# 64 tokens as the stationary side of the attention products, in two column tiles in place of 32 in four

## What was changed

In `attend` the stationary side takes the 64 tokens of a chunk at once. The loop over four column tiles of 32 tokens becomes one over two column tiles of 64, at columns 0 and 64; the moving sides, the places in `B` and the order of accumulation are the same. The state products of a call go from 16 matmuls to 8, the value products from 64 to 32.

```diff
-                        for t in range(4):
-                            n, i = 2 * m + t // 2, t % 2
-                            tok = n * P + HC * cp + 32 * i
+                        for np_ in range(2):
+                            n = 2 * m + np_
+                            tok = n * P + HC * cp
                             at = (cp * H + 8 * g) * D1
-                            mm(B[32 * t:32 * t + 32, at:at + 8 * D1], feat[:, a % 2, 0, g, tok:tok + 32],
+                            mm(B[HC * np_:HC * (np_ + 1), at:at + 8 * D1], feat[:, a % 2, 0, g, tok:tok + HC],
                                st[:, 2 * n + cp, g, :], start=(cp == 0 and g == 0), stop=False,
-                               tile_position=(0, 32 * t), skip_group_check=True)
+                               tile_position=(0, HC * np_), skip_group_check=True)
                 for head in range(H):
                     g, row, e = head // 8, head % 8 // 2, head % 2
-                    for t in range(4):
-                        np_, i = t // 2, t % 2
-                        at = 256 * np_ + P * g + HC * e + 32 * i
-                        last = mm(B[32 * t:32 * t + 32, 0:2 * H * D1].rearrange("p (c h k) -> p c h k", c=2, h=H)[:, :, head, :],
-                                  pw[:, m, row, at:at + 32], vbd[:, a % 2, 2 * m + np_, head, :].rearrange("p (c k) -> p c k", c=2),
-                                  start=False, stop=(head == H - 1), tile_position=(0, 32 * t), skip_group_check=True)
+                    for np_ in range(2):
+                        at = 256 * np_ + P * g + HC * e
+                        last = mm(B[HC * np_:HC * (np_ + 1), 0:2 * H * D1].rearrange("p (c h k) -> p c h k", c=2, h=H)[:, :, head, :],
+                                  pw[:, m, row, at:at + HC], vbd[:, a % 2, 2 * m + np_, head, :].rearrange("p (c k) -> p c k", c=2),
+                                  start=False, stop=(head == H - 1), tile_position=(0, HC * np_), skip_group_check=True)
```

## What the kernel has to compute

```python
kv = jnp.einsum('bhclm,bhcld->bhcmd', Kc, Vc)
ksum = Kc.sum(axis=3)
kv_pre = jnp.cumsum(kv, axis=2) - kv
ks_pre = jnp.cumsum(ksum, axis=2) - ksum
scores = jnp.einsum('bhcim,bhcjm->bhcij', Qc, Kc)
scores = jnp.where(mask, scores, 0.0)
num = jnp.einsum('bhcij,bhcjd->bhcid', scores, Vc) + jnp.einsum('bhcim,bhcmd->bhcid', Qc, kv_pre)
den = scores.sum(-1) + jnp.einsum('bhcim,bhcm->bhci', Qc, ks_pre)
out = num / (den[..., None] + ATT_EPS)
...
h1 = _layer_norm(out + a, g1[l], be1[l])
y = jax.nn.relu(jnp.einsum('bsd,df->bsf', h1, W1[l]) + bf1[l])
y = jnp.einsum('bsf,fd->bsd', y, W2[l]) + bf2[l]
out = _layer_norm(h1 + y, g2[l], be2[l])
```

## Where the time went without the edit

| quantity | value |
| --- | --- |
| median of 3 runs | 2412.84 us |
| the profiled execution: its own time, its span | 2403.87 us, 2402.1 us |
| mean granted TensorE clock | 0.993 |
| PE busy | 2212.0 us (92%), 63104 matmuls |
| PE weight loads busy | 1655.6 us (69%), 63104 loads |
| DVE, ACT, POOL busy | 1714.8, 1220.8, 927.8 us |
| chain that ended last, by engine | PE 91%, issue 6%, DVE 2%, ACT 1% |
| of it, L394 and L386 on PE | 9% and 5% |
| queue of instruction fetches | 499 packets, 8.18 MB |

### Its profile

How to read it: one execution, slowest core, us unless ns; L and a number is a source line. 1 busy time by engine, 2 the same in 40 slices (tenths; PEclk the granted TensorE clock), 3 DMA queues, 4 the chain that set the end, 5 groups by cost and what they waited for, 6 DMA issues and landing times.

```text
span 2402.1 us, 139549 instructions
## 1 busy us (share of the span) xinstructions
PE 2212.0 (92%) x63104; PEld 1655.6 (69%) x63104; DVE 1714.8 (71%) x5548; ACT 1220.8 (51%) x2033; POOL 927.8 (39%) x1025
## 2 busy tenths in 40 slices
PE   5989999999999999999999999999999899999996
PEld 3667677667776767676676767776767676776764
DVE  4777777767777767676766777777777777767675
ACT  3545554545555455545555454555555555454542
POOL 3554654333434343424343433333333343332324
PEclk9999999999999999999999999999999999999999
DMA  3000000010000010000001000001000000100101
GB/s 74 21 13 21 12 21 8 4 33 4 13 4 12 4 34 4 13 4 13 3 8 29 12 4 13 4 8 29 13 4 13 3 13 4 30 25 27 30 21 28
DMA packets 52829, 37.90 MB, mean 16 GB/s; under 512 B 2960, under 2 KB 50704, under 8 KB 52240
## 3 DMA queue, kind: packets, MB, share of 16 engines
q1 hardware_dynamic: 52240, 28.99, 4.3%
HBM read 20.59 MB, written 8.39 MB: 12 GB/s over the span
## 4 chain that ended last, share of the span: by engine, by line
PE 91%; issue 6%; DVE 2%; ACT 1%; POOL 0%; DMA 0%; SPq 0%; POOLq 0%; ACTq 0%
PE G L434 16%; PE G L424 16%; PE B L394 9%; PE X L356 9%; PE X L319 9%; PE G L298 7%; PE B L386 5%; PE G L411 4%; PE G L418 4%; PE G L330 4%; PE G L338 3%; PE B L371 3%; PE G L404 2%; DVE pw L623 1%; ACT relu L540 0%
## 5 line engine op out<-in xcount | busy, mean ns | idle before, releaser
L623 DVE TENSOR_TENSOR pw<-X,cst 128x512 f32<-128x512 f32 x768 | 473.8, 679 | 175.7 <-PE X L356 175.7
L524 ACT ACTIVATE feat<-X 128x512 f32<-128x512 f32 x384 | 198.3, 602 | 568.3 <-PE X L319 568.3
L434 PE MATMUL G<-w,relu 128*128 128x128 f32 x3072 | 397.5, 283 | 9.7 <-issue 8.9
L434 PEld LDWEIGHTS G<-w,relu 128*128 128x128 f32 x3072 | 360.3, 192 | 53.5 <-issue 47.5
L424 PE MATMUL G<-h_dim,w 128*128 128x512 f32 x768 | 382.3, 620 | 13.8 <-issue 2.6
L540 ACT ACTIVATE relu<-G,vec 128x512 f32<-128x512 f32 x384 | 263.9, 688 | 223.8 <-PE G L424 213.6
L779 POOL TENSOR_TENSOR vep<-mv,cst 128x4 f32<-128x4 f32 x224 | 45.8, 204 | 827.0 <-DVE mv L611 826.6
L394 PE MATMUL B<-vbd,pw 128*32 128x18 f32 x24576 | 259.7, 186 | 81.3 <-issue 81.2
L615 DVE TENSOR_SCALAR z<-t,mv,rstd 128x128 f32<-128x128 f32 x768 | 213.7, 342 | 153.5 <-POOL rstd L781 153.5
L806 POOL TENSOR_TENSOR hs<-z,r 128x512 f32<-128x512 f32 x96 | 122.3, 1274 | 480.9 <-DVE z L615 480.9
L394 PEld LDWEIGHTS B<-vbd,pw 128*32 128x32 f32 x24576 | 243.7, 109 | 87.7 <-issue 87.5
(11 more groups left out here) (69 smaller groups left out, 3372.3 us busy)
## 6 DMA issues: line engine op xcount, KB each, us to landing
xin<-in_x SPq DMA_DIRECT2D x16, 256.0 KB, 3.2
xe<-in_x SPq DMA_DIRECT2D x16, 256.0 KB, 3.1
result<-res SPq DMA_DIRECT2D x16, 256.0 KB, 2.4
xin<-result SPq DMA_DIRECT2D x16, 256.0 KB, 3.7
result<-x_tok SPq DMA_DIRECT2D x16, 256.0 KB, 2.9
w<-in_W SPq DMA_DIRECT2D x12, 256.0 KB, 4.4
r<-in_rows SPq DMA_DIRECT2D x6, 448.0 KB, 3.5
w<-in_Wq SPq DMA_DIRECT2D x6, 64.0 KB, 2.2
```

What stands on the lines that cost most here:

```text
L434: last = mm(to[:, n * P:(n + 1) * P], relu[:, k, n * P:(n + 1) * P], weights(c, W_2 + k * P), start=(k == 0), stop=(k == FB - 1))
L623: v.tensor_tensor(pw[:, m, row, :].rearrange("p (a t) -> p a t", a=8), X[:, row, :].rearrange("p (a t) -> p a t", a=8), cst[:, C_CAUSAL:C_ ...
```

## Forecast, written ahead of the run

The prediction took TensorE to bound the kernel: value products add 131 to 173 us, state products nearly nothing, and nearly all of 81 us of stalls return. From +50 to +92 us it took +53, giving 2466 us, range 2320 to 2515.

## Measured

New time over old: 1.0077, so slower.

The changed kernel takes 2431.47 us (median of 4 runs, 2429.19 to 2434.40) against 2411.82 us before: a ratio of 1.0077, with a 95% interval from 1.0052 to 1.0103. It is slower by 0.8%, where 2466 us were forecast. The profiled execution took 2431.63 us, its span is 2429.8 us.

What follows compares the result with a forecast made beforehand.

Steps and rivals of the forecast that it cites:

- TensorE bounds the kernel: Whole kernel: TensorE holds 91% of the chain that ended last, so time added to or taken from attend adds directly.
- The weight load sets the pace of the value products: Value products in attend: 64 columns load in about 55 ns in place of 28, 31 ns a pair in place of 8.4.
- The size of that term: Value products: 0.90 us more in each of 192 calls, +173 us; with full overlap, 27.5 ns a pair, +131 us.
- The state products are free: State products in attend: they stay near 0.5 us a call, half as many pairs at 31 ns in place of 15.5.
- The stalls are instructions used faster than they come: Attend's 81 us of stalls without a releaser, read as instructions not yet fetched; half as many, at a slower pace, relieve them.
- The size of the recovery: Attend's stalls without a releaser: nearly all of 81 us recovered, with a little for stalls elsewhere.
- the sum of +50 to +92 us: Whole kernel: slower value products less the recovered stalls, as a range of net change in time.
- the +53 us that were taken: Whole kernel: the net change chosen from the range of +50 to +92 us, a little for stalls elsewhere included.
- The strongest way to the other side: Value products: issue, not load, sets 8.4 ns; half the pairs save 104 us, stalls 81, about 2228 us; faster given 0.27.

## Afterwards

### Why the forecast had the direction and missed the size

The main cause of the measured outcome: 64 stationary columns hold a column tile for 57 ns where 32 hold it for 34, and only two tiles share that in place of four. A pair of the value products costs 28.4 ns in place of 8.4, and half as many pairs take 2.00 us in place of 1.27 in each of 192 calls, 140 us in all. With only the stationary columns of the value products halved (half of their tokens left out), two tiles and the same count of instructions kept, the pace fell from 28.4 to 16.0 ns and the kernel took 2281.4 us in place of 2431.5. Against the 140 us stand 95 us of idle time of TensorE that went (190.1 us before, 95.3 after) and 16 us of matmul latency before the gaps, which the profile shows as busy time. With the small rest (+2.5 us for the state products, -4.1 us elsewhere) that makes the 27.7 us between the two profiled spans; between the medians it is 0.8%, or 19.7 us, as the profiled execution of the kernel before was 8 us under its median.

- TensorE bounds the kernel, so what is added there moves the end. That was right: with its idle time without a releaser it holds 97% of the chain that ended last, before (91% and 6%) and after (95% and 2%).
- The weight load sets the pace of the value products. That the stationary columns set it is shown by the halved columns; that it is their load follows from the durations of the loads and from loads filling 376.0 of the 383.8 us of these products. The Trainium skill (TensorE: Matmul & The Clock Gate, LDWEIGHTS) lets the time of a load follow its columns and not its rows; the trace after agrees, with mean durations of 110, 138 and 193 ns for 32, 64 and 128 columns of 128 rows and 129 to 132 ns for 64 columns of 32 rows. The loads of the transposes stand apart, with 141 ns for 128 columns.
- The size of that term lay between the two values of the forecast: 31 ns a pair and +173 us if 6 ns stand beside each load, 27.5 ns and +131 us if they overlap it; 28.4 ns and +140 us came. The upper value was 33 us too high.
- The state products are free. Their own length was right: the value products start 0.55 us after them in place of 0.52, and a tile is held for 62 to 63 ns with either width. That they also carry a gain by themselves was not drawn out. With the state products alone changed the kernel was 2.5% faster (ratio 0.9753, 0.9712 to 0.9794), since 32 of the 320 TensorE instructions of a call go at almost no cost and the stalls at the value products fell from 81.2 to 22.3 us. With the value products alone changed it was 1.5% slower (ratio 1.0150, 1.0115 to 1.0184).
- The stalls are instructions used faster than they come. That was right: with as many instructions as before, but 72 moving columns in each value product and so 2.18 us for a call in place of 1.27, the stalls fell from 81.2 to 21.7 us. Fetches of instructions, 256 in each, start no closer than 3.2 us in any of these traces, at least 12.5 ns an instruction; a call used 320 in about 1.8 us, 5.6 ns each. All 117 idle times of over 0.1 us without a releaser in the kernel before stand at the same place of a block of 256 TensorE instructions, to within two instructions, and end 1.2 to 1.6 us after a fetch has landed. No run changed the fetching itself.
- The size of the recovery is the step that failed. The forecast took the 81 us of idle time in front of the value products, nearly all of it, with a little elsewhere. What came back was 111 us: idle time without a releaser fell from 119 to 24 us over all products, which is the whole of the 95 us, and 16 us of latency came back with it. A stalled call loses more than its gap shows: the calls before summed to 341.0 us, and 192 calls of 1.266 us make 243.1, so the stalls cost 98 us at the value products alone. With the measured 140 us and a recovery of 81 us the kernel would have lost 59 us, inside the sum of +50 to +92 us and close to the +53 us that were taken; with 111 us it lost about 28.
- The strongest way to the other side, that the issue of instructions and not the load set the old pace, did not hold: two tiles of 32 columns pace at 16.0 ns and four at 8.4 ns, so the pace goes with the tiles, and matmuls of neighbouring tiles start 6 to 7 ns apart.

### What to carry to other kernels

Before making the stationary side of small matmuls wider over fewer column tiles, compare what holds a tile: where the moving columns hold it (72 here: 62 ns with 32 stationary columns and 63 ns with 64), the wider form halves the instructions at almost no cost; where the stationary columns do (18 moving columns here: 34 ns and 57 ns), half as many pairs took more than half as long again (2.00 us for 1.27). Count instructions as a resource of its own: where a stretch of small pairs leaves idle time with no releaser, removing instructions near it can win more than their busy time shows: here a tenth of those in a call won 58 us, though the busy time of their group stayed (138.4 for 135.9 us). Split a change that touches two loops and time both halves; here one half gained 2.5% and the other lost more.

### What the runs showed of the hardware

Two column widths behind each other cost about 0.1 us at the seam. The time from the first state product to the first value product was 0.52 us for 32 columns in both and 0.55 us for 64 in both, but 0.65 us for 64 and then 32, and 0.64 us for 32 and then 64. The starts of single matmuls place it at the change itself: the first value product starts 156 ns after the last state product where the widths differ, 42 ns after it with 32 columns in both and 56 ns with 64 in both. Over 192 calls 0.1 us is 19 us, which the kernel with the state products alone pays and still gains. The Trainium skill (TensorEngine Tiling (Array Packing), Key Properties) says that a change of the tiling mode, other than a change of tile, drains the engine; these four leads agree.

Instruction fetch was no small cost here: idle time without a releaser made 119 us of the 2402 us before, and 24 us of the 2430 us after. The Trainium skill (Runtime: NRT & Kernel Launch, Instruction fetch mechanics) has the sequencer stream blocks of 256 instructions, with the cost of crossing one mostly hidden. The size of the block agrees with the 120 fetches that went with 30720 instructions; the hiding does not for this kernel, where 81.2 us of idle time stood before the value products and up to 2.1 us in one wait.
